# Selective-scan and expert layer on 8 cores: contiguous loads in order of need, and B rows spread over the partitions by TensorE

### Which function is being tuned?

```python
xn = layernorm(x)                                  # x: (2, 2048, 128)
xz = einsum('bld,ed->ble', xn, W_in); u, z = split(xz, 2)          # D_INNER = 256
u = silu(causal_depthwise_conv(u, conv_w, 4 taps) + conv_b)
dt_r, Bm, Cm = split(einsum('bld,ed->ble', u, W_x), [8, 8 + 16])   # 16 states
dt = softplus(einsum('blr,dr->bld', dt_r, W_dt) + b_dt)
A = -exp(A_log)
# per token t, for each of 256 channels and 16 states:
h = exp(dt_t[..., None] * A) * h + (dt_t * u_t)[..., None] * B_t[:, None, :]
y_t = einsum('bds,bs->bd', h, C_t)
y = (y + u * D) * silu(z)
mamba = einsum('bld,ed->ble', y, W_out)
# experts: 8 of width 64, top 2 by sigmoid(xn @ gate_W), and one shared expert
out = x + mamba + sum_e gate_e * (gelu(xn @ W1_e + b1_e) @ W2_e + b2_e) + shared(xn)
```

### What does the change do?

- x is handed over with the tokens of a partition side by side, so that a partition's part of a load is one contiguous piece; the output is stored in the same layout. The host rearranges both.
- The taps come as one row on one partition (4 KB) instead of two broadcasts of 256 KB. TensorE spreads the row with a matmul by a column of ones into two banks; VectorE takes one half from the bank in one multiplication, ScalarE copies the other.
- The late weights are split: the part for z is issued after the first x tiles have landed, the rest after the near x tiles have landed.
- B of the own tokens no longer goes through DRAM. x_dbl is computed with its B and C rows repeated at partitions 64 and 96; an exact split of these into three bfloat16 parts (high, middle, low) is built by ScalarE and VectorE, and for each state one bfloat16 matmul with a column that picks the three rows puts B on all partitions, in one of two PSUM banks. These are the banks that held dt*u, which moves to SBUF. A spread waits until the input terms of two states earlier are done, and is issued on TensorE three states ahead of the step that TensorE sums.
- C keeps its broadcast loads, with 8 slots instead of 4; hc has 8 slots instead of 6. B of the windows keeps its way through DRAM.

```diff
...
+ROWS_DT = slice(2 * NS, NX)
+MID, LOW = 64, 96
...
-RING, HC_SLOTS, B_SLOTS, C_SLOTS, PAIR = 12, 6, 8, 4, 2
+RING, HC_SLOTS, C_SLOTS, PAIR = 12, 8, 8, 2
+AHEAD = 3
...
-EARLY = dict(ident=P, w_u=DI, chan=3 * DC + KCONV * DC + NS * DC + NE * HID // P, core=PER_CORE, w_x=DC * NX)
+EARLY = dict(ident=P, w_u=DI, chan=3 * DC + KCONV * DC + NS * DC + NE * HID // P, core=PER_CORE, w_x=DC * P, pick=NS)
...
-        B_all = sb("B_all", [P, B_SLOTS, T])
+        split_BC = sb("split_BC", [P, T], BF16)
+        rest_BC = sb("rest_BC", [P, T])
+        pick = sb("pick", [P, NS], BF16)
...
+        conv_w_row = conv_w_all[0:1, :]
+        one_col = sb("one_col", [1, P])
...
+        w_dt_all = sb("w_dt_all", [NX, DI])
+        w_dt_s = w_dt_all[ROWS_DT, :]
...
-        dtu = [bank("dtu%d" % c) for c in range(DC)]
+        spread = [bank("spread%d" % c) for c in range(2)]
...
-        x_rows = x.rearrange("(n p) d -> p n d", p=P)
-        out_rows = out.rearrange("(n p) d -> p n d", p=P)
+        x_rows = x.rearrange("p (n d) -> p n d", d=DM)
+        out_rows = out.rearrange("p (n d) -> p n d", d=DM)
...
+            for_z = LATE["w_gate"] + LATE["w_z"]
+            sp.wait_ge(S["x_near_in0"], 16)
+            load(late_s[:, 0:for_z], late[:, 0:for_z], "z_in")
             x_tiles(DEEP_TILES, "x_deep_in")
-            load(conv_w_all[:, KCONV * P:], conv_w[:, KCONV * P:].broadcast_to([P, KCONV * P]), "conv_w_in1")
-            load(late_s[:, :], late, "late_in")
+            sp.wait_ge(S["x_near_in1"], 16)
+            load(late_s[:, for_z:], late[:, for_z:], "late_in")
             load(scale_s[:, :], route_scale.broadcast_to([P, 1]), "late_in")
             load(expert_rows, expert_rows_h, "late_in")
...
-            sp.dma_start(BC_rows[0:NS, NEAR], x_dbl[ND:ND + NS, NEAR]).then_inc(S["near_rows_out"], 16)
+            sp.dma_start(BC_rows[0:NS, NEAR], x_dbl[0:NS, NEAR]).then_inc(S["near_rows_out"], 16)
             sp.wait_ge(S["x_dbl_done"], 2)
-            sp.dma_start(BC_rows[:, OWN], x_dbl[ND:NX, OWN]).then_inc(S["rows_out"], 16)
+            sp.dma_start(BC_rows[NS:2 * NS, OWN], x_dbl[NS:2 * NS, OWN]).then_inc(S["rows_out"], 16)
...
-            def spread_B(j):
-                n, slot = PAIR * j, PAIR * j % B_SLOTS
-                if n >= B_SLOTS:
-
-                    sp.wait_ge(S["bu_done"], DC * (n - B_SLOTS + PAIR))
-                sp.dma_start(B_all[:, slot:slot + PAIR, :], BC_rows[n:n + PAIR, OWN].rearrange("(a n) t -> a n t", a=1).broadcast_to([P, PAIR, T])).then_inc(B_in[slot // PAIR], 16)
 
...
-            spread_B(0)
-
-            sp.wait_ge(B_in[0], 16)
             spread_C(0)
             spread_B_near(slice(len(GROUPS[0]), NS - DEEP_STATES), "B_near_in1")
-            spread_B(1)
             where_asked(sp, 0, earlier_sp)
             for j in range(2, NS // PAIR):
...
-                spread_B(j)
                 spread_C(j - 1)
...
+            pool.memset(split_BC[:, :], 0.0).then_inc(S["split_zeroed"], 1)
+            pool.memset(one_col[:, :], 1.0).then_inc(S["zeroed"], 1)
...
+            pool.tensor_copy(pick[:, :], pick_f).then_inc(S["pick_cast"], 1)
...
-            act.dma_start(conv_w_all[:, 0:KCONV * P], conv_w[:, 0:KCONV * P].broadcast_to([P, KCONV * P])).then_inc(S["conv_w_in0"], 16)
+            act.dma_start(conv_w_row, conv_w).then_inc(S["conv_w_in"], 16)
...
+            act.wait_ge(S["conv_w_spread"], 2)
+            act.activation(conv_w_all[:, KCONV * P:], pre_bank[:, :], ACT.Copy).then_inc(S["conv_w_copied"], 1)
...
+            act.wait_ge(S["near_filled"], near("x_dbl"))
+            act.wait_ge(S["split_zeroed"], 1)
+            act.activation(split_BC[MID:P, :], bu[0][MID:P, :], ACT.Copy).then_inc(S["BC_high"], 1)
+            act.wait_ge(S["x_dbl_done"], 2)
+            act.activation(split_BC[0:2 * NS, :], x_dbl[0:2 * NS, OWN], ACT.Copy).then_inc(S["BC_high"], 1)
...
+            act.wait_ge(S["BC_rest"], 1)
+            act.activation(split_BC[MID:P, :], rest_BC[MID:P, :], ACT.Copy).then_inc(S["BC_mid"], 1)
...
-                dve.wait_ge(S["conv_w_in0"], 16)
-                for k in range(KCONV):
-                    dve.tensor_tensor(w_conv[:, k, 0:P], w_u_s[:, 0:P], conv_w_all[:, k * P:(k + 1) * P],
-                                      ALU.mult).then_inc(S["conv_w_done"], 1)
+                dve.wait_ge(S["conv_w_spread"], 1)
+                dve.tensor_tensor(w_conv[:, :, 0:P], w_u_s[:, 0:P].rearrange("p (a c) -> p a c", a=1).broadcast_to([P, KCONV, P]),
+                                  bu[0][:, :].rearrange("p (k c) -> p k c", k=KCONV), ALU.mult).then_inc(S["conv_w_done"], 1)
...
+            dve.wait_ge(S["BC_high"], 1)
+            dve.tensor_tensor(rest_BC[MID:P, :], bu[0][MID:P, :], split_BC[MID:P, :], ALU.subtract).then_inc(S["BC_rest"], 1)
...
+                    dve.wait_ge(S["BC_mid"], 1)
+                    dve.tensor_tensor(split_BC[LOW:P, :], rest_BC[LOW:P, :], split_BC[LOW:P, :], ALU.subtract).then_inc(S["BC_split"], 1)
...
-                dve.tensor_tensor(dtu[h][:, :], dt[:, h, OWN], u[:, h, OWN], ALU.mult).then_inc(S["dtu_done"], 1)
+                dve.tensor_tensor(dtu[:, h, :], dt[:, h, OWN], u[:, h, OWN], ALU.mult).then_inc(S["dtu_done"], 1)
...
-                if h == 0 and n % PAIR == 0:
-                    dve.wait_ge(B_in[n % B_SLOTS // PAIR], 16 * (n // B_SLOTS + 1))
+                if h == 0:
+                    dve.wait_ge(S["spread_done"], n + 1)
                 if n:
                     dve.wait_ge(S["h_done"], k - DC + 1)
-                dve.tensor_tensor(bu[h][:, :], dtu[h][:, :], B_all[:, n % B_SLOTS, :], ALU.mult).then_inc(S["bu_done"], 1)
+                dve.tensor_tensor(bu[h][:, :], dtu[:, h, :], spread[n % 2][:, :], ALU.mult).then_inc(S["bu_done"], 1)
...
-            def x_dbl_part(dst, h, cols):
-                return pe.matmul(dst, w_x_s[:, h, :], u[:, h, cols], start=(h == 0), stop=(h == DC - 1))
+            def x_dbl_part(dst, h, cols, rows=NX):
+                return pe.matmul(dst, w_x_s[:, h, 0:rows], u[:, h, cols], start=(h == 0), stop=(h == DC - 1))
+
+            def spread_B(n):
+
+                if n >= 2:
+                    pe.wait_ge(S["bu_done"], DC * (n - 1))
+                pe.matmul(spread[n % 2][:, :], pick[:, n:n + 1].broadcast_to([P, P]), split_BC[:, :], start=True, stop=True).then_inc(S["spread_done"], 1)
 
...
-            pe.wait_ge(S["zeroed"], 1)
+            pe.wait_ge(S["zeroed"], 2)
             for n in range(WARM_UP):
                 pe.matmul(bu[0][0:GK, 0:TT * GK], gates_c[:, 0, :], gates_c[:, :, :].rearrange("p n g -> p (n g)"), start=True, stop=True)
+            pe.wait_ge(S["conv_w_in"], 16)
+            for h, at in enumerate((bu[0], pre_bank)):
+                pe.matmul(at[:, :], one_col[:, :], conv_w_row[:, h * KCONV * P:(h + 1) * KCONV * P],
+                          start=True, stop=True).then_inc(S["conv_w_spread"], 1)
             pe.wait_ge(S["weights_in"], 16)
...
-            pe.wait_ge(S["late_in"], 16 * N_LATE)
+            pe.wait_ge(S["z_in"], 16)
...
+                    pe.wait_ge(S["pick_cast"], 1)
+                    pe.wait_ge(S["BC_high"], 2)
+                    pe.wait_ge(S["split_zeroed"], 1)
+                    pe.wait_ge(S["BC_split"], 1)
+                    pe.wait_ge(S["x_dbl_done"], 1)
+                    for n in range(2):
+                        spread_B(n)
...
+            pe.wait_ge(S["late_in"], 16 * N_LATE)
...
             for k in range(STEPS):
+                if k % DC == 0:
+                    for n in range(2, AHEAD) if k == 0 else ():
+                        spread_B(n)
+                    if k // DC + AHEAD < NS:
+                        spread_B(k // DC + AHEAD)
...
-    w_x = np.concatenate([a["W_x"][:RANK], np.zeros((1, DI), np.float32), a["W_x"][RANK:RANK + NS][::-1], a["W_x"][RANK + NS:][::-1]], 0)
+    w_BC = np.concatenate([a["W_x"][RANK:RANK + NS][::-1], a["W_x"][RANK + NS:][::-1]], 0)
+    w_x = np.concatenate([w_BC, a["W_x"][:RANK], np.zeros((MID - 2 * NS - RANK, DI), np.float32), w_BC, w_BC], 0)
+
+    picks = np.zeros((P, NS), np.float32)
+    for n in range(NS):
+        for first in (0, MID, LOW):
+            picks[first + n, n] = 1.0
...
+    in_tiles = lambda v: v.reshape(-1, P, DM).transpose(1, 0, 2).reshape(P, -1)
...
```

More of the change, by code:

```diff
@@ L139, in mamba_moe_kernel @@
         relu = sb("relu", [P, DC, T])
+        dtu = sb("dtu", [P, DC, T])
         soft_near = sb("soft_near", [P, DC, NW])
@@ L188, in packed @@
             return pack[:, first:first + columns[name]]
-        ident, w_u_s, chan, core, w_x_s = (packed(early_s, EARLY, n) for n in EARLY)
+        ident, w_u_s, chan, core, w_x_s, pick_f = (packed(early_s, EARLY, n) for n in EARLY)
         w_gate_s, w_z_s, w1_s, ws1_s, w_o_s, w2_s = (packed(late_s, LATE, n) for n in LATE)
@@ L194, in mamba_moe_kernel @@
         w2_s = w2_s.rearrange("p (c d) -> p c d", c=EC)
-        w_dt_s = sb("w_dt_s", [ND, DI])
+        w_dt_all = sb("w_dt_all", [NX, DI])
```

(60 more changed lines are left out.)

### What does the profiler show before the change?

The page is one execution under the profiler, slowest core; times in us unless marked ns, Lnnn a source line. Parts: engine busy times, 40 slices in busy tenths (PEclk is TensorE's granted clock), DMA queues, the critical chain, the costliest instruction groups (busy, mean ns, idle before and its releaser), DMA issues.

```text
span 132.8 us, 1069 instructions; the slowest of 8 cores (123.5 to 132.8 us)
## 1 busy us (share of the span) xinstructions
PE 100.4 (76%) x231; PEld 41.7 (31%) x231; DVE 102.8 (77%) x179; ACT 57.2 (43%) x109; POOL 68.1 (51%) x96
## 2 busy tenths in 40 slices
PE   6700899999999759799974099518979508999991
PEld 3200633433553212143311043104212103656561
DVE  0204678768419939999999999999399999999942
ACT  1200235669889900869950007991996000000000
POOL 1201186951301980894672498649995025776400
PEclk9996589886688866875888758885555755788888
DMA  4996100005624999849999930049105000500002
GB/s 101 84 254 216 53 0 0 2 20 70 172 102 138 126 180 311 219 52 108 82 131 186 313 145 0 0 105 157 59 2 158 0 0 0 157 6 0 0 0 79
DMA packets 9432, 12.58 MB, mean 95 GB/s; under 512 B 2235, under 2 KB 4754, under 8 KB 9418
## 3 DMA queue, kind: packets, MB, share of 16 engines
q1 hardware_dynamic: 8968, 11.88, 40.8%
q10 hardware_dynamic: 450, 0.55, 3.4%
HBM read 12.09 MB, written 0.34 MB: 94 GB/s over the span
## 4 chain that ended last, share of the span: by engine, by line
PE 26%; issue 25%; DMA 23%; DVE 11%; POOL 10%; SPq 2%; POOLq 0%; DVEq 0%
DMA B_all<-BC_rows 14%; PE y L1177 11%; DMA x_tok<-x 8%; POOL hc L661 5%; POOL w_input L581 4%; DVE ring L1001 4%; DVE bu L982 3%; PE bu L1064 3%; PE bu L1073 2%; PE post_bank L1188 2%; PE pre_bank L1188 2%; DMA BC_rows<-x_dbl 1%; PE bu L1117 1%; SPq L484 1%; PE pre_bank L1242 1%
## 5 line engine op out<-in xcount | busy, mean ns | idle before, releaser
L1177 PE MATMUL y<-hc,early_s 128*128 128x512 f32 x64 | 47.1, 857 | 20.3 <-POOL hc L661 20.1
L661 POOL TENSOR_TENSOR hc<-ring,C_all 128x512 f32<-128x512 f32 x31 | 39.5, 1285 | 35.9 <-DVE ring L1001 27.1
L1001 DVE TENSOR_TENSOR_SCAN ring<-ring,w_decay,bu 128x512 f32<-128x512 f32 x32 | 39.3, 1257 | 0.0
L982 DVE TENSOR_TENSOR bu<-dtu,B_all 128x512 f32<-128x512 f32 x32 | 20.5, 684 | 8.9 <-issue 6.7
L1177 PEld LDWEIGHTS y<-hc,early_s 128*128 128x128 f32 x64 | 13.5, 249 | 43.0 <-POOL hc L661 37.7
L720 ACT ACTIVATE ring<-dt,early_s 128x512 f32<-128x512 f32 x32 | 20.8, 710 | 0.6 <-issue 0.5
L991 DVE TENSOR_TENSOR_SCAN w_decay<-w_decay,w_input 128x228 f32<-128x228 f32 (+3 forms) x8 | 12.1, 1552 | 0.0
L816 DVE BATCH_NORM_STATS2 bn<-x_tok 128x6 f32<-128x128 f32 x9 | 2.0, 279 | 11.0 <-DMA x_tok<-x 11.0
L712 ACT ACTIVATE w_decay<-dt,early_s 128x56 f32<-128x56 f32 (+7 forms) x32 | 10.2, 400 | 0.0
L581 POOL TENSOR_TENSOR w_input<-w_dtu,B_deep 128x264 f32<-128x264 f32 (+4 forms) x5 | 7.4, 1487 | 0.0
L588 POOL TENSOR_TENSOR w_input<-w_dtu,B_near 128x224 f32<-128x224 f32 (+2 forms) x6 | 4.6, 794 | 4.1 <-DMA B_near<-BC_rows 4.1
(11 more groups left out here) (167 smaller groups left out, 141.6 us busy)
## 6 DMA issues: line engine op xcount, KB each, us to landing
B_all<-BC_rows SPq DMA_DIRECT2D x8, 512.0 KB, 11.4
C_all<-BC_rows SPq DMA_DIRECT2D x8, 512.0 KB, 6.7
late_s<-late SPq DMA_DIRECT2D x1, 836.0 KB
B_near<-BC_rows SPq DMA_DIRECT2D x1, 392.0 KB, 8.7
B_deep<-BC_rows SPq DMA_DIRECT2D x1, 300.0 KB, 5.4
conv_w_all<-conv_w ACTq DMA_DIRECT2D x1, 256.0 KB, 7.6
x_tok<-x SPq DMA_DIRECT2D x1, 256.0 KB, 11.6
conv_w_all<-conv_w SPq DMA_DIRECT2D x1, 256.0 KB, 11.7
```

The costliest lines, as they stand in the source:

```text
L661: pool.tensor_tensor(hc[:, k % HC_SLOTS, :], ring[:, k % RING, :], C_all[:, n % C_SLOTS, :], ALU.mult).then_inc(S["hc_done"], 1)
L982: dve.tensor_tensor(bu[h][:, :], dtu[h][:, :], B_all[:, n % B_SLOTS, :], ALU.mult).then_inc(S["bu_done"], 1)
L1001: dve.tensor_tensor_scan(ring[:, k % RING, :], ring[:, k % RING, :], bu[h][:, :], enters, ALU.mult, ALU.add).then_inc(S["h_done"], 1)
L1177: pe.matmul(y[k % DC][:, :], ident, hc[:, k % HC_SLOTS, :], start=False, stop=False, skip_group_check=True).then_inc(S["hc_used"], 1)
```

### How long did it take before?

| | |
|---|---|
| Time, median of 3 runs | 133.34 us (133.19 to 133.79) |
| Span of the profiled execution, slowest core (core 3) | 132.8 us |
| Spans of the 8 cores | 123.5 to 132.8 us |
| PE busy | 100.4 us (76%), 231 matmuls |
| DVE busy | 102.8 us (77%), 179 instructions |
| ACT busy | 57.2 us (43%) |
| POOL busy | 68.1 us (51%) |
| DMA | 12.58 MB in 9432 packets |
| Broadcast loads of B, of C | 8 of 512 KB each, median 11.4 us and 6.7 us to landing |
| Broadcast loads of the taps | 2 of 256 KB |

### What happened to the run time?

Run time went down by 3.9%.

The changed kernel takes 128.06 us (median of 4 runs, 127.89 to 128.30) against 133.28 us: a ratio of 0.961, interval 0.958 to 0.965. The forecast was 125.8 us in a range of 122.5 to 129.5 us.

The account below looks back on a forecast made before the run. Late x and the TensorE-VectorE chain after it bound the start, VectorE bounds the kernel from step 0. The sum was 133.3 - 5.5 - 2.1 - 1.3 + 1.4 = 125.8 us, range 122.5 to 129.5 us.

Parts of the forecast that it names:

- Earlier x: At the start, near x arrives at about 6 us and the transposes start near 9 us: 5.5 us gained, all on the path.
- The split of B: On VectorE's path ahead of the loop, two added subtractions of 0.7 us each: 1.4 us more.
- The wait for B in the loop: VectorE's wait of 2.1 us for B in the loop goes: 2.1 us gained.
- The branch: VectorE's 4.6 us wait at the first branch shrinks with lighter traffic: up to 2.5 us back, 1.3 us counted.
- The spreads stay off the path: In the loop, the 16 spreads of 0.6 us run on TensorE, which has idle time; nothing added to the sum.
- The feared way: Spreads queue in TensorE's order; all 16 land on VectorE's path, 9.6 us come back, 135.4 us; chance of slower 0.05.

### Why was the prediction right, and where three of its steps missed?

The forecast was 125.8 us, the time is 128.06 us: inside the range and in the forecast direction, with a gain of 5.2 us where 7.5 us were forecast. That the sum came out so near is in part luck, as errors of both signs offset each other. Between the profiled slowest cores, the stretch up to the last dt*u product (the last one ahead of the 32 steps of the loop) gave 3.1 us where 5.5 less 1.4 us were counted, the wait at the first branch took 2.8 us more where 1.3 us were to come back, and the loop gave 5.3 us where 2.1 us were counted.

**The main cause of the gain is the earlier near x.** The start was limited by near x (tiles 4 to 8 of the nine; deep x is tiles 0 to 3), whose second part VectorE read at 11.74 us, as it shared the DMA engines with 512 KB of broadcast taps, the late weights and deep x. It is now read at 5.3 to 5.6 us on all cores. With the loads and taps changed alone the kernel took 129.81 us against 134.43 us on the same chip, a ratio of 0.961 (0.930 to 0.993), and the whole change has 0.961 too, on another chip. The B spread alone took 134.6 us against 134.43 us, with near x late again.

Near x was issued ahead of most of that even before the change, so it did not stand in a line behind it. These are the queue of ScalarE's loads, which has half of the taps before, and the second load of near x (KB, us to landing), in the first 14 us of the slowest cores before and after:

```profile
q10 hardware_dynamic: 450, 0.55, 32.7%
...
x_tok<-x SPq DMA_DIRECT2D x1, 192.0 KB, 10.5
...
q10 hardware_dynamic: 308, 0.39, 9.1%
...
x_tok<-x SPq DMA_DIRECT2D x1, 192.0 KB, 4.3
```

That queue took 32.7% of the time of the 16 DMA engines and takes 9.1% now, which speaks for the taps. But the loads were changed in four ways at once (x in contiguous pieces, the taps, the late weights, and deep x issued only after the first part of near x has landed), while the forecast counted only the taps and the late weights. Which of the four brings near x forward was not tried.

**Earlier x, forecast 5.5 us: right.** With the loads alone the last dt*u product ends 5.35 us earlier (mean of the cores). TensorE was indeed what came next: its warm-up and two tap spreads of 1.0 to 1.1 us each ended at 9.5 us, and the transposes ran at 9.60 us where 9 us were forecast. That this fits is luck in part: the warm-up ended at 7.6 us and not at 5.8 us, and the tap spreads were counted at up to 1.9 us each. On the profiled core 4 only 3.1 us are left at the last dt*u, since the split comes off and its TensorE clock fell besides (below).

**The split of B, forecast +1.4 us: the right step, too small.** It cost 1.9 us on top of the loads (28.30 to 30.21 us in the mean) and 2.1 us alone. The two subtractions were sized right, 0.69 us each, but each also waits for a ScalarE conversion, 0.53 and 0.84 us: a chain between two engines was priced as the work of one. (Subtractions and waits come to 2.8 us, so a part of them took the place of other idle time.)

**The wait for B in the loop, forecast -2.1 us: too small.** On the slowest core the loop fell from 86.1 us to 80.8 us, by 5.3 us; in the mean from 83.2 to 80.0 us. Of the 5.3 us only 2.15 us is the wait for B, and five of the eight cores had no such wait. The wait of 2.1 us at the second branch went too, but 1.8 us for a decay of ScalarE came. The other 2.9 us were hidden in busy time: VectorE is busy for 78.8 us of the loop instead of 81.6 us, and in the mean of the cores for 78.1 us instead of 80.3 us. With the loads alone the mean is 79.9 us and with the B spread alone 77.9 us, so this goes with the spread. One way in which it can be hidden shows in a sum over two elements, which took 2259 ns on core 3 before and takes at most 1198 ns on any core after (though not all shrank: a sum of 128x976 grew from 1146 to 2159 ns). This is the timeline of GpSimd there, core 3 before, and that instruction of VectorE, read alone:

```profile
78.20 2.24 POOL L573 TENSOR_TENSOR w_dtu<-dt,u 128x976 f32<-128x976 f32 x1
...
L881 DVE TENSOR_TENSOR win_sum<-win_sum x1: 2259/2259/2259, 78.2 to 78.2; 128x2 f32<-128x2 f32 x1
```

Both start at 78.2 us and last 2.24 and 2.26 us: the tiny instruction lasts as long as GpSimd's. The Trainium skill, in "SBUF — State Buffer", section "Who interferes with whom", states that a VectorE instruction with two SBUF inputs contends with a GpSimd instruction that reads SBUF and that the loser blocks for the whole instruction. The two durations agree with that; no run here changed the pairing by itself, and how much of the 2.9 us is of this kind was not worked out.

**The branch, forecast -1.3 us: the wrong sign.** This is the step that failed. The 4.6 us wait at the first branch was to shrink, since B was gone from the queues. On the slowest core it grew to 7.4 us, in the mean from 5.05 to 6.88 us. C has eight slots now and nothing of B ahead of it, so two of its loads (1 MB) leave SyncE at 31.20 us, just when VectorE comes to its branch. The code behind the branch is brought by DMA too and shares the engines with C. With those C loads held back until VectorE was through, the wait fell to 3.6 to 4.1 us on every core; with the branch left out it vanished, no code packet passed between 20 us and the first input term on any core, and the kernel took 122.62 us where it took 128.06 us with the branch, on another chip (the kernel before took 134.43 and 133.28 us on the two). The Trainium skill, in "Runtime: NRT & Kernel Launch", section "Instruction fetch mechanics", states that "A taken branch whose target isn't in the current 2-page window forces a DMA fetch of the target page before execution can continue". The trace agrees: on core 2 the last three of five code packets pass at 36 to 37 us, and VectorE goes on at 38.70 us. In the mean of the cores the fifth starts 4.8 us after the last dt*u product, and 1.3 us after it with those C loads held; from there VectorE needs 2.1 and 2.6 us. What those packets wait for exactly is open: 512 KB more in the queue lengthened the wait by 0.4 us only, where 1.5 us and more were expected, and some 3.5 us stay when both C and window rows are held.

**The spreads stay off the path, as forecast.** The feared way, all 16 spreads on VectorE's path for 135 us, did not come: VectorE shows no wait for a spread, and the loop takes 79.9 us on seven of eight cores.

Why the B half then brings nothing that the times show: in the mean of the cores it takes 4.4 us out of the loop when added to the loads (84.36 to 80.01 us), and gives back 1.9 us for the split and 1.0 us at the branch. What is left, 1.4 us, is below the uncertainty of the run with the loads alone.

### What carries over to other kernels?

A load issued earlier is not free because nothing waits for it: ask what else goes through the same DMA engines at that moment, and count code behind a branch among it. Where an intermediate goes from a DMA round trip to on-chip work, price the chain between the engines with its waits, and read every stretch on all cores: the slowest core sets the metric, and it is not the same one before and after. A named wait is not what its removal gives: here 2.15 us for B went together with 5.3 us of the loop, as busy time can hold waits as well, while in place of the 2.1 us at the second branch came 1.8 us for another engine.

### What was not expected of the hardware?

The wait at a branch that is not taken into its body: 3.5 to 4.1 us at least on VectorE, up to 8.9 us with loads under way; at the second branch before, 2.1 us on the slowest core. This is VectorE's alone: at the same first branch TensorE stood 0.7 to 0.9 us and ScalarE 0.4 to 0.5 us on all eight cores of the kernel after. What sets VectorE apart was not tried.

TensorE's granted clock set a second delay of single cores. Core 4 is the slowest core after; this is its row against that of core 3, from 12 to 14 us (PE, PEld, DVE, ACT, POOL busy, then the granted clock, DMA share and GB/s), and the same pair of matmuls on both:

```profile
12.00:14.00 2.00, 2.00 (x4) 0.71 (x3) 1.36 (x4) 0.70 (x4) 1.83 (x4) 0.53 0.03 9
...
12.00:14.00 2.00, 2.00 (x6) 0.91 (x5) 1.89 (x5) 0.39 (x1) 2.00 (x3) 1.00 0.04 11
```

```profile
11.46 1.94 PE L1141 MATMUL bu<-xnT,early_s 128*128 128x512 f32 x2
...
10.24 1.03 PE L1141 MATMUL bu<-xnT,early_s 128*128 128x512 f32 x2
```

Core 4 fell to near half, the lower level of 1.2 GHz, where core 3 kept 2.4 GHz, with TensorE busy on both ahead of it; the same matmuls took 1.94 instead of 1.03 us, and the last dt*u product ended 1.7 us later. Part of that is the warm-up, which ended 0.8 us later on core 4. Core 7 fell likewise (0.50 from 10 to 12 us), and its last dt*u product ended at 31.32 us; the six cores that kept 2.4 GHz ended theirs at 29.7 to 30.0 us. Why the clock fell on some cores only was not tried.
